# Linear attention and MLP on 8 cores: where the expansions of the query normalisers sit, and in which accumulator banks

## The diff under test

The four expansions of one half go to B0, B1, D0, D1 instead of B0, B1, K0, K1. The first half runs right behind the features ahead of group 6 of a slot (it ran behind group 4), the second right behind the features ahead of group 0 of the next slot (it ran behind group 6). The waits follow the banks: features no longer wait for normalisations; norms and denominators do. VectorE's order follows, and its first LayerNorm square moves ahead of the last chunk's late normalisations.

```diff
-        FOUR = [B0, B1, K0, K1]
+        FOUR = [B0, B1, D0, D1]
...
# query_norms(c)
                 if c > 0:
                     t.wait_ge(S["act_e1"], c)
+                    if c > 1:
+                        t.wait_ge(S["dve_qn"], 8 * (c - 1))
...
# query_features(c, p)
-                if c >= 1 and p == 6:
-                    t.wait_ge(S["dve_qn"], 8 * (c - 1) + 2)
-                elif c >= 2 and p == 0:
-                    t.wait_ge(S["dve_qn"], 8 * (c - 2) + 6)
...
# denom(c)
                 else:
                     t.wait_ge(S["dve_den"], c)
+                    t.wait_ge(S["dve_qn"], 8 * c)
...
# expand_four(c, h)
-                t.wait_ge(S["act_qt"], 8 * (c + 1) + 6 + 2 * h)
+                t.wait_ge(S["act_e1"], c + 2)
...
# out_group: t.wait_ge(S["dve_qn"], 24) goes from n 10 and 11 to ln2_sums(0)
...
# TensorE's order, slot s, group j
                     if 1 <= s <= 4 and j % 2 == 0:
                         query_features(s - 1, j)
+                    if 2 <= s <= 4 and j == 6:
+                        expand_four(s - 2, 0)
+                    if 3 <= s <= 5 and j == 0:
+                        expand_four(s - 3, 1)
                     if s < 4:
                         query_group(s, j)
...
-                    if 2 <= s <= 4 and j in (4, 6):
-                        expand_four(s - 2, (j - 4) // 2)
...
# VectorE's order, slot sl, group j
-                if ln == 0:
-                    ln2_square(0)
-                    ln2_square(1)
                 for j in range(8):
+                    if 2 <= sl <= 4 and j == 6:
+                        for g in (2, 3, 0, 1):
+                            normalise(sl - 2, g, FOUR[g])
+                    if 3 <= sl <= 5 and j == 0:
+                        for g in (2, 3, 0, 1):
+                            normalise(sl - 3, 4 + g, FOUR[g])
+                        if ln == 0:
+                            ln2_square(1)
                     if sl < 4:
                         query_square(sl, j)
                     else:
                         ...
                         residual(sl - 4, j)
+                        if sl == 4 and j == 6:
+                            ln2_square(0)
...
-                    if 2 <= sl <= 4 and j in (4, 6):
-                        for g in (2, 3, 0, 1):
-                            normalise(sl - 2, 2 * (j - 4) + g, FOUR[g])
```

More of the change, by code:

```diff
@@ L441, in out_group @@
                     t.wait_ge(S["act_qt"], 32)
-                    t.wait_ge(S["dve_qn"], 24)
                 else:
@@ L453, in ln2_sums @@
                     t.wait_ge(S["act_e1"], NC1)
+                    t.wait_ge(S["dve_qn"], 24)
                     t.wait_ge(S["dve_l2q"], 2)
```

## The computation

```python
def feature_map(x, rf):                    # 16 heads of 64, 64 features
    proj = einsum('bhnd,fd->bhnf', x, rf) / sqrt(64)
    return exp(proj - norm(x, axis=-1))

x  = x + attn(layernorm(x))                # x: (8, 2048, 1024)
#   q, k, v = layernorm(x) @ w_qkv.T ; q', k' = feature maps
#   out = (q' @ (k'.T @ v)) / (q' . sum(k') + 1e-6) ; out @ w_out.T + b_out
x  = x + relu(layernorm(x) @ W1 + b1) @ W2 + b2      # 1024 -> 4096 -> 1024
```

## Baseline

| what | us |
|---|---|
| time before, median of 3 runs (751.5 to 753.38) | 753.2 |
| the profiled execution's own time | 753.03 |
| its span on the slowest core | 751.5 |
| TensorE matmuls busy | 731.4 (97%) |
| VectorE busy | 248.2 (33%) |
| ScalarE busy | 231.2 (31%) |
| one features bundle, start to next group (209.29 to 209.63) | 0.34 |
| one residual addition on VectorE | 0.75 |

### One profiled run, no edit

How to read it: one execution, slowest core, us unless ns; L and a number is a source line. 1 busy time by engine, 2 the same in 40 slices (tenths; PEclk the granted TensorE clock), 3 DMA queues, 4 the chain that set the end, 5 groups by cost and what they waited for, 6 DMA issues and landing times.

```text
span 751.5 us, 10117 instructions; the slowest of 8 cores (748.5 to 751.5 us)
## 1 busy us (share of the span) xinstructions
PE 731.4 (97%) x3968; PEld 333.6 (44%) x3968; DVE 248.2 (33%) x329; ACT 231.2 (31%) x338; POOL 24.8 (3%) x39
## 2 busy tenths in 40 slices
PE   6979999999999999999999999999999999999997
PEld 2435555553333344444444444444444444444443
DVE  5265644235345797233003013013013013023023
ACT  2343535345666567330220220210210210310310
POOL 5000000000000000000000000000000000000000
PEclk9999999999999999999999999999999999999999
DMA  8998004292300444400071800170800260725025
GB/s 127 162 165 130 1 2 113 35 202 101 113 1 1 57 57 57 57 0 1 2 88 24 112 0 1 14 91 9 112 1 1 27 86 4 109 61 163 2 79 145
DMA packets 20590, 47.21 MB, mean 63 GB/s; under 512 B 1600, under 2 KB 1984, under 8 KB 20544
## 3 DMA queue, kind: packets, MB, share of 16 engines
q0 software_dynamic: 15408, 29.76, 28.6%
q1 hardware_dynamic: 5136, 16.80, 7.9%
HBM read 67.92 MB, written 8.39 MB: 102 GB/s over the span
## 4 chain that ended last, share of the span: by engine, by line
PE 87%; DMA 5%; DVE 2%; issue 2%; ACT 1%; POOL 1%; DVEq 0%; ACTq 0%; POOLq 0%
PE PA L189 31%; PE PB L189 21%; PE PC L189 17%; PE PD L189 15%; DMA wv_bf<-wv 5%; PE PC L369 1%; PE PC L300 1%; PE PD L218 1%; DVE qt_sb L925 0%; POOL xst L1118 0%; POOL wk_bf L1118 0%; DVE M_bf L911 0%; ACT q_c L651 0%; ACT qt_sb L655 0%; PE PD L227 0%
## 5 line engine op out<-in xcount | busy, mean ns | idle before, releaser
L813 ACT ACTIVATE wq_bf<-PB,b_sb 128x1024 bf16<-128x1024 f32 x32 | 35.7, 1114 | 265.9 <-PE PB L189 265.9
L189 PE MATMUL PC<-wq_bf,qt_sb 128*128 128x512 bf16 x512 | 115.7, 379 | 1.1 <-DVE x_sb L1105 1.1
L189 PE MATMUL PB<-u,qt_sb 128*128 128x512 bf16 x512 | 115.7, 379 | 0.0
L189 PE MATMUL PA<-u,qt_sb 128*128 128x512 bf16 x512 | 115.7, 379 | 0.0
L189 PE MATMUL PD<-wq_bf,qt_sb 128*128 128x512 bf16 (+1 forms) x512 | 114.9, 377 | 0.0
L1105 DVE TENSOR_TENSOR x_sb<-x_sb,PC 128x1024 f32<-128x1024 f32 x24 | 29.3, 1221 | 189.8 <-PE PC L189 189.8
L189 PEld LDWEIGHTS PC<-wq_bf,qt_sb 128*128 128x128 bf16 x512 | 50.1, 98 | 61.7 <-issue 1.6
L189 PEld LDWEIGHTS PB<-u,qt_sb 128*128 128x128 bf16 x512 | 50.0, 98 | 60.6 <-issue 0.4
L189 PEld LDWEIGHTS PA<-u,qt_sb 128*128 128x128 bf16 x512 | 50.0, 98 | 60.5
L189 PEld LDWEIGHTS PD<-wq_bf,qt_sb 128*128 128x128 bf16 x512 | 50.2, 98 | 59.7
L189 PE MATMUL PB<-wv_bf,u 128*128 128x512 bf16 x256 | 58.2, 379 | 2.1 <-DMA wv_bf<-wv 1.7
(11 more groups left out here) (125 smaller groups left out, 509.7 us busy)
## 6 DMA issues: line engine op xcount, KB each, us to landing
qt_sb<-w POOLq DMA_DIRECT2D x16, 1024.0 KB, 11.1
x_sb<-xs SPq DMA_DIRECT2D x4, 2048.0 KB, 11.4
outT<-ostg SPq DMA_DIRECT2D x15, 512.0 KB, 3.6
xst<-xs POOLq DMA_DIRECT2D x3, 1024.0 KB, 31.3
wk_bf<-wk POOLq DMA_DIRECT2D x4, 512.0 KB, 15.0
wv_bf<-wv POOLq DMA_DIRECT2D x2, 1024.0 KB, 30.9
wq_bf<-wq POOLq DMA_DIRECT2D x1, 2048.0 KB, 46.2
woutT_bf<-wout POOLq DMA_DIRECT2D x1, 2048.0 KB, 17.9
```

Of the source, the lines that this page charges most:

```text
L189: return t.matmul(out, lhsT, rhs, start=k == 0, stop=k == n - 1)
L813: s.activation(out=h_sb[:, (n % 8) * 1024:(n % 8 + 1) * 1024], in_=ps[:], func=AF.Relu, bias=b1s[:, g * 4 + n % 4:g * 4 + n % 4 + 1]).then ...
```

## Measured

New time over old: 1.0039, so close to no change.

The changed kernel takes 755.47 us (median of 6 runs, 754.72 to 756.1) against 753.2 us before. The medians are 2.27 us apart. The estimated ratio is 1.0039 with a 95% interval of 1.0029 to 1.0049, which is 2.2 to 3.7 us (the quotient of the medians is 1.0030): slower by 0.3 to 0.4%. Some runs fell into a slower state (one of six before the change, 813.18 us, and four in the experiments); the ratios leave them out, and the medians, which hold them, would move by at most 0.16 us without them. The profiled execution took 756.1 us. Its slowest core also had a lower granted clock (0.75 from 40 to 50 us), long before the changed stretch, so its span of 754.6 us is not compared with that of before; stretches are.

The account below looks back on a forecast made before the run. The prediction took TensorE to bound the changed stretch: 753.2 us less 1.86 (removed holes) less 0.5 (shape changes) plus 4.7 (new wait) gives 755.5 us, range 753.4 to 757.3 us.

Parts of the forecast that it names:

- The new wait: On TensorE before denominators and norms, until four normalisations are done: 1.3 us in two slots, 2.1 in third, +4.7 us.
- the third hole: Third slot's wait: VectorE first does a residual addition (0.75 us) and one half of the 2.35 us squares; 2.1 us.
- The removed holes: TensorE's waits before expansions (0.48 us) and features 0 (0.45 us), each in two slots, go: -1.86 us.
- Changes of matmul shape: Five of six expansions follow features directly, each saving one shape change on TensorE at 0.1 us: -0.5 us.
- The way that the prediction named for the other side: Expansion matmuls hide wholly behind same bundle's features, up to 0.32 us five times: 754.4 us; within 0.3% had chance 0.45.
- The sum: 753.2 - 1.86 - 0.5 + 4.7 = 755.5 us, all on TensorE's stream, which the second half follows one to one.

## Afterwards

### Why the prediction was right, and where two of its terms were not

The main cause of the slowdown is a new wait on TensorE. The second half of the expansions now fills the banks of the denominators and the norms just one group ahead of them, and they wait until VectorE has normalised all four banks: 1.41, 1.41 and 2.03 us of idle, 4.85 us together. With that wait cut to the two normalisations that read those very banks, and nothing else changed, the kernel took 751.13 us, 1.62 us under the kernel before that ran beside it, where the changed kernel with 755.47 us was 2.27 us over it. Against the holes that went, the new ones lengthened the changed stretch by 1.62 us on cores whose clock held; on five cores the clock fell behind the longest hole, which cost them 1.65 us more.

1. **The new wait: right in mechanism and nearly in size.** The prediction added VectorE's square, its four normalisations and the wake-up, and set them against one group of TensorE: 1.3 us twice and 2.1 us once, 4.7 us in all. Measured were 4.85 us. The first two holes are 0.1 us longer than predicted, since TensorE went on 0.25 us after the last normalisation (217.79 to 218.04) and not 0.15 us after it. Its reason for the third hole, a square moved ahead of the normalisations, was right as well: with that square back behind them it shrank to 1.34 us, with the second one ahead too it grew to 4.06 us.

2. **The removed holes: right in kind, too small by 1.06 us.** The prediction took off the 1.86 us of idle that the brackets show. Distances between starts show more. A group of eight matmuls that another shape follows takes 1.83 us to the next start where nothing waits. Core 5 of the kernel before:

```profile
204.16 1.90 PE L189 MATMUL PA<-u,wq_bf 128*128 128x512 bf16 x8
206.54 0.39 PE L418 MATMUL PB<-rRb,expf_bf 32*128 32x512 bf16 x2 [0.48 <-ACT qt_sb L655]
...
206.87 1.90 PE L189 MATMUL PA<-u,wq_bf 128*128 128x512 bf16 x8
208.75 0.41 PE L369 MATMUL PC<-q_c,rf_bf 64*64 64x512 bf16 x4
209.09 1.90 PE L189 MATMUL PA<-u,wq_bf 128*128 128x512 bf16 x8
210.92 0.39 PE L418 MATMUL PB<-rRb,expf_bf 32*128 32x512 bf16 x2
```

   The first distance is 2.38 us, so this hole costs 0.55 us and not 0.48: the modelled end of the last matmul (1.90 us) lies 0.07 us behind the start of an unhindered next one. The second is 1.88 us, a delay of 0.05 us without any bracket. So counted, the four holes cost 2.12 us, and three such delays ahead of the features of group 6 (which by the program waited for normalisations) 0.21 us; with the new banks at the old places, where these go and nothing is added, the stretch shrank by 2.33 us, which is their sum. Another 0.59 us went ahead of the first LayerNorm sums and average. That stretch, from the last denominators to the first average, is the shorter the longer the third hole is: 7.40 us with none, 7.12 with 0.83 us, 7.06 with 1.34 us, 6.82 with 2.03 us at a full clock. Most likely VectorE and ScalarE catch up while TensorE stands idle; that was not tested by itself. Together 2.92 us went.

3. **Changes of matmul shape: the estimate of 0.1 us holds.** Two groups in a row, sixteen matmuls, take 3.56 us to the next start (206.28 to 209.84 on the profiled core of the changed kernel), a group that another shape follows 1.83 us: 2 x 1.83 - 3.56 = 0.10 us. The Trainium skill, TensorEngine Tiling (Array Packing), section Tiling Modes, says that a change of the tiling mode drains the array; the trace shows a cost of 0.10 us at such a change, but not what it consists of. The way that the prediction named for the other side, an expansion that hides wholly behind the features, did not come: it still holds the stream 0.33 us (210.18 to 210.51 on the profiled core).

4. **The sum: its number is right by luck, by two errors that cancel.** The prediction put +2.34 us on TensorE's stream and nothing else, and came to 755.5 us. The step that failed is that the whole slowdown lies on the stream. The stream grew by only 1.62 us on the three cores whose clock held, mainly because the removed holes were worth 2.92 us and not 1.86; the rest of the slowdown is the clock (5). Between equal instructions of core 5 (features of slot 2, of slot 3, of slot 4, last denominators, first average):

| stretch | before, us | after, us | difference |
|---|---|---|---|
| features of slot 2 to those of slot 3 | 18.65 | 17.01 | -1.64 |
| slot 3 to slot 4 | 18.66 | 18.82 | +0.16 |
| slot 4 to the denominators of slot 5 | 19.39 | 23.08 | +3.69 |
| denominators to the first average | 7.40 | 6.82 | -0.58 |

   The first line gains its old holes and an expansion that moved on to the next slot; the third carries two of the new holes (1.41 and 2.02 us) and that expansion. By distances between starts the three new holes cost 1.48, 1.48 and 2.09 us. With the 2.92 us that went and five changes of shape at 0.10 us this is 5.05 - 2.92 - 0.50 = 1.63 us, against the 1.62 us measured.

5. **The clock: not in the prediction.** Behind the 2.03 us hole the granted clock fell from 1.00 to 0.50 on five of eight cores, the next eight matmuls took 3.00 to 3.56 us instead of 1.90, and those cores lost 1.65 us. The Trainium skill, TensorE: Matmul & The Clock Gate, in its parts on the clock gate and on why this matters for kernels, says that idle between bursts of matmuls brings back the lower of two clock levels; the trace agrees in kind, 1.00 to 0.50. This hole is shorter than the gaps that the page warns of, and there the measurement decides. Where the clock held, the time followed the stretch: with the square put back the stretch grew by 1.18 us and the time by 1.16, with the wait cut they shrank by 1.67 and 1.62 us (with the old places by 2.33 and 2.99, which fits less well). In the changed kernel the stretch without the clock grew by 1.62 us, and the time by 2.27 us by the medians or 2.9 us by the ratio, whose 95% interval of 2.2 to 3.7 us does not hold 1.62. So the clock's share is about 0.65 to 1.3 us, and the noise allows no finer split. That it is less than the 1.65 us fits with a time that is that of the slowest core: the cores' spans differ by 3 us without it (748.5 to 751.5 us before), and not every core lost its clock.

### What to carry to other kernels

When a buffer's owner changes, look for the next writer of the new buffer and count how much of the reader's work, in its written order, fits between: here two groups of TensorE's time hid four normalisations and one group did not. Where several readers share a counter, let the waiting engine wait for the count of its own bank's reader and put that reader first; that alone was worth some 4 us here. Measure a hole by the distance between starts, against the same distance where nothing waits, since the idle shown in brackets was too small by 0.07 us a hole and left short delays out. Price the longest single hole apart from the sum of all, since the clock may fall behind it.

### What the runs showed of the hardware

- A single hole of 2.03 us in an otherwise dense stream was followed by half the granted clock on five of eight cores, one of 4.06 us on all eight, one of 1.34 us on none, and the two holes of 1.41 us in the same kernel as the 2.03 us on none; each is one profiled execution. On the five cores the loss was 1.65 us, four fifths of the hole itself.
- The cores of one kernel, with the same program and holes equal to 0.01 us, split: three of them kept the clock at 1.00 behind the same hole.
- Four 32-row expansions that write four banks hold the stream 0.32 to 0.33 us, behind a full group as directly behind the 64x64 features; what the neighbourhood saves is only the change of shape, 0.10 us. With five of these the account of the changed stretch closes to 0.01 us.
